# Attention and feed-forward on 8 cores: five PSUM banks for scores in 17 pairs, steps in twos, and V of ten tiles ahead of K

**Profiler page.** One profiled execution on the slowest core, in us unless ns is written; L12 is line 12 of the kernel. 1 busy time (PEld: TensorE's weight loads), 2 busy tenths in 40 slices (PEclk: granted clock), 3 DMA queues, 4 the chain that ended last, 5 costly groups with the idle time before them and its releaser, 6 DMA issues.

```text
span 2153.2 us, 30094 instructions; the slowest of 8 cores (2138.8 to 2153.2 us)
## 1 busy us (share of the span) xinstructions
PE 2062.7 (96%) x9688; PEld 855.9 (40%) x9688; DVE 804.8 (37%) x1338; ACT 786.4 (37%) x1276; POOL 505.9 (23%) x656
## 2 busy tenths in 40 slices
PE   3898999999999999999999999999999999999999
PEld 1443222223223333334444444444444444444444
DVE  5542456576686344353352122222222222222222
ACT  2334989999887777670100100000100100000100
POOL 0000216445422534444111111111111111111111
PEclk9999999999999999999999999999999999999999
DMA  8533211122213222223444444456444444444446
GB/s 201 155 85 95 37 33 30 30 40 70 50 30 118 69 79 79 69 79 139 146 151 152 156 147 156 150 178 208 149 157 149 154 153 151 156 149 155 151 153 195
DMA packets 73555, 258.65 MB, mean 120 GB/s; under 512 B 8512, under 2 KB 8768, under 8 KB 71360
## 3 DMA queue, kind: packets, MB, share of 16 engines
q0 software_dynamic: 61344, 222.98, 34.2%
q1 hardware_dynamic: 12064, 33.76, 4.5%
HBM read 169.29 MB, written 8.39 MB: 83 GB/s over the span
## 4 chain that ended last, share of the span: by engine, by line
PE 85%; DVE 6%; ACT 4%; issue 3%; DMA 2%; DVEq 0%; ACTq 0%; POOL 0%; SPq 0%; POOLq 0%
PE pf L339 66%; PE pav L368 9%; PE ps L357 6%; ACT et L734 3%; PE ps L284 3%; PE ps L274 2%; DMA ring<-x 1%; DMA q<-wvt 1%; DVE bst L433 1%; DVE rm L503 1%; DVE qm L499 1%; DVE q L491 0%; PE pav L262 0%; DVE et L447 0%; DVE bias_s L472 0%
## 5 line engine op out<-in xcount | busy, mean ns | idle before, releaser
L339 PE MATMUL pf<-q,ring 128*128 128x512 bf16 x4096 | 897.6, 380 | 4.3 <-DVE q L595 2.6
L734 ACT ACTIVATE et<-ps,bias_s 128x512 bf16<-128x512 f32 x1024 | 621.5, 706 | 125.4 <-PE ps L359 119.6
L339 PEld LDWEIGHTS pf<-q,ring 128*128 128x128 bf16 x4096 | 399.7, 98 | 492.1 <-issue 13.5
L702 ACT ACTIVATE th<-pf,sg_s 128x512 f32<-128x512 f32 x128 | 88.1, 688 | 1038.0 <-PE pf L339 1037.9
L770 POOL DMA_DIRECT2D ring<-wf x384 | 204.6, 533 | 1072.8 <-PE pf L339 1055.1
L339 PE MATMUL pf<-fused,ring 128*128 128x512 bf16 x2048 | 447.3, 379 | 0.3 <-DVE tm L510 0.3
L339 PEld LDWEIGHTS pf<-fused,ring 128*128 128x128 bf16 x2048 | 200.0, 98 | 242.9 <-issue 2.4
L368 PE MATMUL pav<-et,v_tm 128*128 128x512 bf16 x1024 | 285.5, 381 | 4.1 <-DVE fused L550 3.3
L525 DVE SCALAR_TENSOR_TENSOR sqb<-th,pf 128x512 bf16<-128x512 f32 x128 | 88.0, 687 | 432.8 <-ACT th L702 432.6
L357 PE MATMUL ps<-q,k_fm 64*128 64x512 bf16 x512 | 185.5, 385 | 23.9 <-ACT et L734 22.9
L532 DVE SCALAR_TENSOR_TENSOR fused<-pf,su_s,sqb 128x512 bf16<-128x512 f32 x128 | 96.1, 750 | 275.0 <-PE pf L339 274.6
(11 more groups left out here) (103 smaller groups left out, 1077.0 us busy)
## 6 DMA issues: line engine op xcount, KB each, us to landing
ring<-wf POOLq DMA_DIRECT2D x384, 512.0 KB, 3.4
ring<-wqt POOLq DMA_DIRECT2D x32, 512.0 KB, 5.2
ring<-x SPq DMA_DIRECT2D x11, 1024.0 KB, 8.9
q<-x SPq DMA_DIRECT2D x5, 1024.0 KB, 6.2
x1a<-xt SPq DMA_DIRECT2D x1, 4096.0 KB, 15.9
x1b<-xt SPq DMA_DIRECT2D x2, 2048.0 KB, 9.7
yt<-x1a SPq DMA_DIRECT2D x16, 256.0 KB, 4.1
yt<-x1b SPq DMA_DIRECT2D x16, 256.0 KB, 4.0
```

The costliest lines, as they stand in the source:

```text
L339: ins = t.matmul(bank, w, rhs, start=(c == 0), stop=(c == n - 1))
L702: a.activation(th[:], fbank[GI[key] % 2][:], AF.Tanh, scale=sg_s[:, 16 * qt + it:16 * qt + it + 1]).then_inc(S["th"], 1)
L734: a.activation(et[:, (2 * n + s) % 10, :], sbank[2 * (n % 2) + s][:], AF.Exp, bias=bias_s[:, 2 * P + s:2 * P + s + 1], scale=0.125).then_i ...
```

**Timings so far.**

| what | before |
|---|---|
| profiled execution, its own time | 2154.99 us |
| its span (slowest core; all: 2138.8 to 2153.2) | 2153.2 us |
| TensorE busy | 2062.7 us (96%) |
| VectorE, ScalarE, GpSimd busy | 804.8, 786.4, 505.9 us |
| chain that ended last, by engine | PE 85%, DVE 6%, ACT 4%, issue 3%, DMA 2% |
| exponentials, L734: 1024 | 621.5 us, 0.607 us each |
| full matmuls, L339 with `fused`: 2048 | 447.3 us, 0.218 us each |
| TensorE (L357) waiting for exponentials, 140 to 900 us | 22.5 us in 46 waits |
| TensorE busy from 0 to 20, 20 to 40, 40 to 60, 60 to 80 us | 1.86, 6.03, 15.69, 15.35 us |

**Task.**

```python
h = layernorm(x)                                  # x (4, 2048, 2048), f32
q, k, v = h @ Wq.T, h @ Wk.T, h @ Wv.T            # 32 query heads, 8 key heads, of 64
a_dot = softmax(q k^T / 8) v                      # over all 2048 keys
s = elu(q)                                        # by query group, 512 wide
a_mem = (s @ memory) / (s @ memory_norm)
x = x + a_dot * (1 - sigmoid(w)) + a_mem * sigmoid(w)
h = layernorm(x)
fuse = silu((h @ w_gate) * s_gate) * ((h @ w_up) * s_up)      # int8 weights, 8192 wide
x = x + (fuse @ w_down) * s_down
```

**Change tried.** The four score banks and the two others become one list of six, and a bank is given to each group ahead of time in program order (`take`); a user waits for the one that had the bank before it. In the 17 pairs below 21 without a memory stage (`FIVE`) scores use banks 0 to 4 and the rest bank 5, steps go in twos (scores of both, then gathering, then filling), and the filling is cut into eight batches whose borders are those of the groups. The Q projections of the second half and the second layer norm move between pairs. In the first stage K follows V of tiles 9, 11 and 13, the K weights are loaded three tiles later, and VectorE and ScalarE take the work of the tiles in another order.

```diff
-LN2_STEPS = {18: (9, 11, 13, 15), 19: (2, 8, 9, 11, 13, 15), 20: (2, 8, 9, 11, 13, 15)}
+LN2_STEPS = {18: (3, 8, 9, 11, 13), 19: (3, 8, 9, 11, 13), 20: (2, 3, 8, 9, 11, 13)}
 LN2_AT = {16 * P + k: c for c, (P, k) in enumerate((P, k) for P, ks in LN2_STEPS.items() for k in ks)}
-Q1_AT = {3: (0,), 5: (1,), 8: (2,), 11: (3,), 14: (4, 5), 15: (6,), 16: (7, 8), 17: (9, 10), 18: (11,), 19: (12, 13),
-         20: (14, 15)}
+Q1_AT = {1: (0,), 2: (1,), 3: (2,), 4: (3,), 7: (4,), 10: (5,), 13: (6,), 14: (7,), 15: (8,), 16: (9, 10),
+         17: (11, 12), 18: (13,), 19: (14,), 20: (15,)}
...
+FIVE = [P for P in range(F_FROM) if P not in MEM_AT]
...
+    elif P == 0:
+        return [("kn", 15), ("q", 1, 0), ("q", 2, 0), ("qn", 1, 0)]
+    else:
+        big = [("q", P + 2, 0)] if P < 14 else []
+        big += [("q", j, 1) for j in js]
+        small = [("qn", js[0], 1)] if len(js) == 2 else []
+        if P in FIVE:
+            if len(big) == 1:
+                return norms + big
+            if len(norms) == 2:
+                return big[:1] + norms + big[1:]
+            return big[:1] + norms + ls + big[1:] + small
+        groups = md + big[:1] + mf[0:2] + ls + big[1:] + small + mf[2:4]
+    parts = parts_of(groups)
+    n = len(parts)
+    for at, norm in reversed(list(zip((3, 7), norms))):
+        parts.insert(at * n // 16, (norm, 0))
+    return parts
...
-KN_AT = {i: (i - 6,) for i in range(6, 14)}
-KN_AT.update({14: (8, 9), 15: (10, 11)})
-SQUARE_AT = {i: (i - 6,) for i in range(6, 14)}
-SQUARE_AT.update({14: (8, 9), 15: (10, 11)})
-PRO_KN = [("kn", m) for m in range(12)]
-
-POST = [("k", 3, 0), ("k", 3, 1), ("k", 3, 2), ("q", 0, 0), ("kn", 12), ("kn", 13), ("k", 3, 3), ("kn", 14), ("qn", 0, 0)]
-Q_FIRST = POST[3:4]
-PAIRS = [pair_groups(P) for P in range(32)]
+KN_AT = {11: (0, 1), 12: (2, 3), 13: (4, 5), 14: (6, 7), 15: (8, 9)}
+SQUARE_AT = KN_AT
+MAX_AT = {13: (0, 1), 14: (2, 3), 15: (4, 5)}
+PRO_KN = [("kn", m) for m in range(10)]
+POST = [("kn", 10), ("kn", 11), ("k", 3, 0), ("k", 3, 1), ("k", 3, 2), ("q", 0, 0), ("kn", 12), ("kn", 13),
+        ("k", 3, 3), ("kn", 14), ("qn", 0, 0)]
+Q_FIRST = [("q", 0, 0)]
...
+def batches_of(groups):
+    large = [g for g in groups if group_size(g) > 1]
+    rest = 8 - (len(groups) - len(large))
+    out = [[]] if rest > 6 or rest > 3 * len(large) else []
+    rest -= len(out)
+    for g in groups:
+        if g in large:
+            n = -(-rest // (len(large) - large.index(g)))
+            rest -= n
+            out += [parts_of([g])[k * 16 // n:(k + 1) * 16 // n] for k in range(n)]
+        else:
+            out.append([(g, 0)])
+    return out
+PARTS = [pair_parts(P) for P in range(32)]
+BATCHES = {P: batches_of(PARTS[P]) for P in FIVE}
+PARTS = [[x for b in BATCHES[P] for x in b] if P in FIVE else PARTS[P] for P in range(32)]
...
+for _P, _bs in BATCHES.items():
+    FILL[_P] = [[] for k in range(16)]
+    for _k, _b in enumerate(_bs):
+        FILL[_P][2 * _k] = _b
...
+def take(what, banks):
+    bank = min(banks, key=lambda b: _use[b][-1][1] if _use[b] else -1)
+    BANK[what] = bank
+    BEHIND[what] = _use[bank][-1][0] if _use[bank] else None
+    _when[0] += 1
+    _use[bank].append((what, _when[0]))
...
+_open = set()
+take_parts(parts_of(PRO_KN + [g for g in POST if g[0] in ("kn", "qn")]), (4, 5))
+for _P in range(32):
+    for _k in range(16):
+        for _s in range(2):
+            take(("sc", 2 * (16 * _P + _k) + _s), (0, 1, 2, 3, 4) if _P in FIVE else (0, 1, 2, 3))
+        if _P not in FIVE and _P < F_FROM:
+            take_parts(FILL[_P][_k], (4, 5))
+        elif _k % 2:
+            take_parts(FILL[_P][_k - 1] + FILL[_P][_k], (5,) if _P in FIVE else (4, 5))
+take_parts(parts_of(FFN_ORDER), (4, 5))
...
+K_AFTER = {9: 0, 11: 1, 13: 2}
 KV = []
 for _i in range(16):
     KV.append(("v", _i))
-    if _i % 4 == 0 and _i > 0:
-        KV += [("k", _i // 4 - 1, kc) for kc in range(4)]
+    if _i in K_AFTER:
+        KV += [("k", K_AFTER[_i], kc) for kc in range(4)]
...
-        sbank = [pst("ps%d" % i) for i in range(4)]
+        sbank = [pst("ps%d" % i) for i in range(6)]
         avb = [pst("pav0"), pst("pav1")]
-        fbank = [pst("pf0"), pst("pf1")]
...
+            def free(what):
+                if what and what[0] == "sc":
+                    t.wait_ge(S["ex"], what[1] + 1)
+                elif what:
+                    t.wait_ge(S["ffree"], GI[what] + 1)
             def part(key, c):
                 kind = key[0]
-                gi = GI[key]
-                bank = fbank[gi % 2][:]
+                bank = sbank[BANK[key]][:]
                 n = group_size(key)
-                if c == 0 and gi >= 2:
-                    t.wait_ge(S["ffree"], gi - 1)
+                if c == 0:
+                    free(BEHIND[key])
...
-                if n >= 2:
-                    t.wait_ge(S["ex"], 2 * (n - 1))
-                t.matmul(sbank[2 * (n % 2)][:], k_fm[0:64, kc, k * 128:(k + 1) * 128], q[0:64, P % 16, :],
+                for h in range(2):
+                    free(BEHIND["sc", 2 * n + h])
+                t.matmul(sbank[BANK["sc", 2 * n]][:], k_fm[0:64, kc, k * 128:(k + 1) * 128], q[0:64, P % 16, :],
                          start=True, stop=True, tile_position=(0, 0))
-                t.matmul(sbank[2 * (n % 2) + 1][:], k_fm[64:128, kc, k * 128:(k + 1) * 128], q[64:128, P % 16, :],
-                         start=True, stop=True, tile_position=(64, 0)).then_inc(S["sc"], 1)
+                t.matmul(sbank[BANK["sc", 2 * n + 1]][:], k_fm[64:128, kc, k * 128:(k + 1) * 128],
+                         q[64:128, P % 16, :], start=True, stop=True, tile_position=(64, 0)).then_inc(S["sc"], 1)
...
-                    if P < F_FROM:
+                    if P < F_FROM and P not in FIVE:
                         scores(P, k)
...
-            moments(1)
-            normalize(1)
-            moments(2)
-            for i in range(2, 16):
-                if i < 15:
+            for i in range(1, 16):
+                if i <= 8:
+                    moments(i)
+                if 8 <= i < 15:
                     moments(i + 1)
                 normalize(i)
-                if i >= 8:
-                    evacuate(("kn", i - 8))
+                for m in MAX_AT.get(i, ()):
+                    evacuate(("kn", m))
                 for m in SQUARE_AT.get(i, ()):
                     k_square(m)
+            evacuate(("kn", 6))
+            evacuate(("kn", 7))
+            k_square(10)
+            k_square(11)
...
-                g.wait_ge(S["apply"], kc + 1)
+                g.wait_ge(S["apply"], kc + 4)
                 g.dma_start(out=wk[:, kc, :], in_=wkt_d[kc], single_packet=True).then_inc(S["wk%d" % kc], 16)
-            g.wait_ge(S["apply"], 6)
+            g.wait_ge(S["apply"], 10)
...
-                    y.wait_ge(S["wv3"], 16)
+                    y.wait_ge(S["wv2"], 16)
```

More of the change, by code:

```diff
@@ L54, in group_size, with parts_of, pair_parts @@
     return {"q": 16, "g": 16, "u": 16, "d": 16, "md": 4, "mf": 4}.get(key[0], 1)
-def pair_groups(P):
+def parts_of(groups):
+    return [(g, c) for g in groups for c in range(group_size(g))]
+def pair_parts(P):
     m = MEM_AT.get(P)
@@ L61, in pair_groups @@
     ls = [("ls", 0, 0), ("ls", 0, 1)] if P == LS_AT else []
-    before = Q1_AT.get(P - 1, ())
     norms = [("qn", P + 1, 0)] if 1 <= P <= 14 else [("kn", 15)] if P == 0 else []
-    norms += [("qn", j, 1) for j in before[-1:]]
+    norms += [("qn", j, 1) for j in Q1_AT.get(P - 1, ())[-1:]]
+    js = Q1_AT.get(P, ())
     if P >= F_FROM:
@@ L68, in pair_groups @@
         f = ffn_groups(0)[at:at + 4]
[L69 to L79, removed]
+        groups = md + f[0:1] + mf[0:2] + f[1:3] + mf[2:4] + f[3:4]
+    elif P == 0:
[16 more added lines that the diff above has]
+    return parts
 def ffn_groups(b):
@@ L88, in ffn_groups @@
     return out
-KN_AT = {i: (i - 6,) for i in range(6, 14)}
-KN_AT.update({14: (8, 9), 15: (10, 11)})
-SQUARE_AT = {i: (i - 6,) for i in range(6, 14)}
-SQUARE_AT.update({14: (8, 9), 15: (10, 11)})
-PRO_KN = [("kn", m) for m in range(12)]
-POST = [("k", 3, 0), ("k", 3, 1), ("k", 3, 2), ("q", 0, 0), ("kn", 12), ("kn", 13), ("k", 3, 3), ("kn", 14), ("qn", 0, 0)]
-Q_FIRST = POST[3:4]
-PAIRS = [pair_groups(P) for P in range(32)]
+KN_AT = {11: (0, 1), 12: (2, 3), 13: (4, 5), 14: (6, 7), 15: (8, 9)}
[21 more added lines that the diff above has]
+PARTS = [[x for b in BATCHES[P] for x in b] if P in FIVE else PARTS[P] for P in range(32)]
+PAIRS = [[g for g, c in p if c == group_size(g) - 1] for p in PARTS]
 FFN = [ffn_groups(0), ffn_groups(1)]
@@ L109, with steps_of, take_parts @@
 MI = {m: i for i, m in enumerate(MEM_AT.values())}
-def steps_of(groups):
-    parts = [(g, c) for g in groups for c in range(group_size(g))]
+def steps_of(parts, steps):
     n = len(parts)
-    return [parts[k * n // 16:(k + 1) * n // 16] for k in range(16)]
-FILL = [steps_of(p) for p in PAIRS]
```

(59 more changed lines are left out.)

**After the run.** The edit cost 2.3% of the run time.

The kernel after took 2207.46 us (median of four; 2205.51 in the best run) against 2156.43 us before, a ratio of 1.0234 (95% interval 1.0194 to 1.0275): slower, outside the forecast range of 2108 to 2150 us. In three of those four runs two neighbouring cores, another two in each run, had a lower granted clock than the rest and ended some 20 us after them. Runs in which a whole die had a lower clock, such as the fourth (2490.00 us), came with the kernel before too and are left out of every ratio. Measured again later beside the kernel before, without such cores, the same kernel took 2188.51 us against 2158.54, a ratio of 1.0140 (1.0125 to 1.0154).

What follows compares the result with a forecast made beforehand. The prediction took x's arrival to set the first stage's end, and ScalarE's exponentials beside TensorE to bound the pairs; 2157 - 10 (first stage) - 18 (pairs) = 2129 us, range 2108 to 2150.

Steps and rivals of the forecast that it cites:

- 10 us won in the first stage: First stage: with V of ten tiles ahead of K, it ends near 170 us instead of 180, about 10 us.
- 18 us in pairs 0 to 20: Pairs 0 to 20: cheaper scores and fewer waits for exponentials save 18 us of some 480, above a ScalarE floor near 420.
- The step that failed: Pairs with two or three other stages: they fall from about 21 to about 19.5 us, where 32 exponentials take 19.4.
- let TensorE's waits for exponentials partly go: Pairs 0 to 20: 22.5 us of TensorE's waits for exponentials partly go, counted within the 18 us.
- the first danger: 17 pairs with one bank for other stages: two 1.5 us waits behind VectorE each, 51 us, giving 2180 us; slower 0.07.
- The saving of steps in twos: Pairs 0 to 20: a step's scores fall from 0.42 to 0.31 us, 29 us over 272 steps if TensorE bounded all.
- TensorE would meet the tiles as they come: First stage: with K weights loaded later, TensorE takes each tile on arrival, at 4.34 us a tile, using some 36 us idle.
- tile 9 near 78 us: First stage: tile 9 comes near 78 us; its V, 6 more tiles and 17 projections take 89 us, ending near 170.
- the fifth: First stage: the x tile whose transfer the chain is still on at 59.7 us, before TensorE turns to K.

**Why the prediction was wrong.**

The forecast was 2129 us: 10 us won in the first stage and 18 us in pairs 0 to 20. The kernel took 2207.46 us against 2156.43, and 2188.51 us against 2158.54 when measured again.

- **The main cause: with one PSUM bank for all other stages, TensorE waits for that bank behind VectorE's queue.** In the profile after, groups of other stages waited 20.6 us in pairs 0 to 20 until VectorE had taken the maximum of a norm out of the bank, against 3.4 us before. VectorE had two reciprocals of the softmax sums, 0.9 us each, standing ahead of it, and ScalarE ran empty behind TensorE. With two banks for the other stages (and four for scores) these waits were gone. With one bank, but those reciprocals moved to later steps and nothing else changed, they fell to 9.5 us, the stage fell from 502.3 to 481.8 us (core 0) and the kernel took 2166.92 us in one run.
- **The second cause is the same thing in the four pairs with a memory stage.** Their norms now come behind the memory sum, in its bank, and wait 2.1 us for its four reciprocals (8.5 us in four pairs). With the norms put ahead of that sum as well the stage took 471.3 us, against 467.6 us before, and the kernel 2154.92 us against 2156.48 (ratio 0.9978, 0.9944 to 1.0012). The two repairs account for 31.0 of the 34.7 us by which the stage had grown.
- **The step that failed** is the one that gave the pairs with two or three other stages about 19.5 us. It set TensorE's matmuls against ScalarE's exponentials, took it that a bank would be empty by the time its next user came, and let TensorE's waits for exponentials partly go. Pairs 2 to 4, with two projections, took 23.9 to 25.5 us, and 21.2 us with the reciprocals moved, and the waits for exponentials in pairs 0 to 20 grew from 17.2 to 43.0 us. The prediction did name the first danger, two waits of 1.5 us in each of the 17 pairs (51 us) and 2180 us, and gave slower 0.07. In pairs 2 to 4 the two waits were 0.96 and 1.98 us, together as it had priced them; most of the other pairs had one or none, so the stage's sum was 20.6 us. What it lacked was VectorE's own order around the new places of the norms, which stands in the program: reciprocals at steps 4 to 7, norms at 6 and 8.
- **The saving of steps in twos came in TensorE's work and not in the time.** A step's scores did fall from 0.42 to 0.31 us, 29 us over the stage by the forecast's sum, of which, with other gains, it counted 18. With the reciprocals moved, TensorE was busy for 416.2 us of pairs 0 to 20 instead of 436.8, 20.7 us less; but it waited 38.8 us for exponentials instead of 17.2, 21.6 us more. With both repairs that wait was still 39.7 us, and the kernel no faster than before. Taking the 17 pairs singly instead of in twos, with the reciprocals moved, cost 10.3 us (492.1 against 481.8), but the waits for the norms' bank rose by 15.1 us in that run, so it does not give the price of the scores by itself. There the waits for exponentials were 14.3 us, with the same moved filling and the same banks, which points to the twos and their uneven batches as what makes them long; it is not shown, since TensorE stood longer for that bank in the same run.
- **The first stage gave nothing.** Some 10 us were forecast from V of ten tiles ahead of K, since TensorE would meet the tiles as they come. Alone the new first stage made a ratio of 1.0022 (0.9990 to 1.0055), and the median start of the pairs over the cores was 179.5 us against 179.6. The forecast had tile 9 near 78 us; it was loaded at 71.8 us and normalized by 80.9, but its V ended only at 91.9. What failed is that TensorE meets the tiles as they come: in the kernel after it stood for 7.5 us, to 76.7, because VectorE's order puts the moments of tile 9 ahead of the normalization of tile 8. The same order stands in the kernel before, where the transfer that ends at 59.7 us is tile 6's, the seventh, and not the fifth as the prediction reads it. That this wait is most of the missing 10 us is an estimate from its 7.5 us; the order was not changed in a run.
- **The rest of the first measurement, about 19 us, is a low granted clock.** Two of eight cores had 0.81 of the clock through the first stage, began the pairs at 200.5 and 198.4 us where core 0 began them at 181.0, and the time is that of the slowest core. The same kernel measured again had no such cores (2188.51 us). What brings the low clock on two cores is left open: it was seen in three of the four runs of the first measurement and none of four of the second. It is not bound to the change: in two of 13 runs of the kernel before (2174.11 and 2175.76 us), too, the mean clock of cores 2 and 3 was 0.976 to 0.978 and they ended last.

**What to carry to other kernels.**

Before taking a buffer away from a rotation, write down for each user of what is left which instruction frees it and what stands ahead of that instruction in its engine's program order; the wait here was that queue, not the duration of the freeing instruction. A short instruction that frees a bank (0.63 us here) should stand ahead of long work that nobody waits for soon (the reciprocals). A saving in one engine's work is worth nothing where that engine then waits longer for another: here 20.7 us less work met 21.6 us more waiting. And when a loss shows on some cores only, compare the cores' clocks before explaining it with the program.

**What was not expected of the hardware.**

Two neighbouring cores of one die can be granted 0.81 of the clock for 100 us while the other two of that die, with TensorE as busy, are granted 1.00. And VectorE, 61% busy between 300 and 400 us, held up a stage in which TensorE and ScalarE were both at 84%: its total load hardly changed (804.8 us before, 813.5 after); what changed is which of its instructions stood ahead of the ones that free the bank.
